# Mask rows through a small stencil, and VectorE making more of the query and key pieces, in an attention and mixture-of-experts kernel

**Trace summary.** How to read it: one execution, slowest core, us unless ns; L and a number is a source line. 1 busy time by engine, 2 the same in 40 slices (tenths; PEclk the granted TensorE clock), 3 DMA queues, 4 the chain that set the end, 5 groups by cost and what they waited for, 6 DMA issues and landing times. The chain is left out here.

```text
span 493.2 us, 8599 instructions
## 1 busy us (share of the span) xinstructions
PE 386.8 (78%) x3151; PEld 219.2 (44%) x3151; DVE 328.4 (67%) x574; ACT 284.1 (58%) x445; POOL 229.8 (47%) x351
## 2 busy tenths in 40 slices
PE   8057996278698886786989999889899888779744
PEld 7044652133243442433747667647557444234212
DVE  3663879757988797782355369553377578885774
ACT  2001446145476576573757768678668867665691
POOL 6485524136777877755000005100004177777771
PEclk9756978767999999995989999999999999997869
DMA  8959459612221272169798677774845493321462
GB/s 138 173 164 236 138 162 381 229 44 86 66 71 45 89 230 72 50 166 300 213 248 217 177 203 208 215 207 131 230 137 174 136 267 88 91 52 48 130 174 62
DMA packets 84482, 77.06 MB, mean 156 GB/s; under 512 B 12280, under 2 KB 74712, under 8 KB 83928
## 3 DMA queue, kind: packets, MB, share of 16 engines
q1 hardware_dynamic: 72336, 59.48, 42.7%
q0 software_dynamic: 5184, 9.28, 7.6%
q10 hardware_dynamic: 6920, 7.74, 5.1%
HBM read 46.03 MB, written 33.56 MB: 161 GB/s over the span
## 5 line engine op out<-in xcount | busy, mean ns | idle before, releaser
L1006 DVE TENSOR_REDUCE row_max<-ring 128x2 f32<-128x1024 f32 (+2 forms) x192 | 192.1, 1039 | 70.3 <-PE ring L700 69.0
L869 ACT ACTIVATE probs<-ring 128x768 f32<-128x768 f32 (+1 forms) x192 | 158.4, 886 | 46.0 <-PE ring L720 44.5
L734 PE MATMUL ring<-probs,v_cols 128*32 128x512 f32 (+3 forms) x1024 | 88.6, 493 | 9.3 <-ACT probs L869 8.6
L720 PE MATMUL ring<-q_strip,k_strip 63*128 63x128 bf16 (+3 forms) x512 | 65.2, 314 | 32.1 <-DMA q_strip<-max_rows 13.2
L700 PE MATMUL ring<-k_strip,q_strip 60*128 60x256 bf16 (+3 forms) x512 | 68.9, 312 | 17.1 <-DVE row_max L1006 6.8
L1201 POOL CAST max_cut<-row_max 128x16 bf16<-128x16 f32 x32 | 8.0, 251 | 148.9 <-DVE row_max L1006 148.8
L1227 POOL DMA_INDIRECT pair_in<-y_rows,place x64 | 63.1, 986 | 27.1 <-issue 16.5
L1214 POOL DMA_INDIRECT slot_rows<-xn,place x64 | 62.8, 981 | 18.6 <-issue 16.0
L734 PEld LDWEIGHTS ring<-probs,v_cols 128*32 128x32 f32 x1024 | 33.0, 121 | 64.8 <-issue 45.2
L876 ACT COPY o_cols<-ring 128x512 f32<-128x512 f32 x32 | 18.7, 586 | 58.5 <-PE ring L734 58.5
L720 PEld LDWEIGHTS ring<-q_strip,k_strip 63*128 63x128 bf16 x512 | 21.1, 96 | 60.5 <-ACT probs L869 19.6
(11 more groups left out here) (139 smaller groups left out, 450.5 us busy)
## 6 DMA issues: line engine op xcount, KB each, us to landing
area<-w_pack SPq DMA_DIRECT2D x39, 321.0 KB, 3.3
q_strip<-q_rows SPq DMA_DIRECT2D x64, 96.0 KB, 3.1
k_strip<-k_rows SPq DMA_DIRECT2D x64, 96.0 KB, 2.9
area<-slot_rows SPq DMA_DIRECT2D x39, 128.0 KB, 4.0
y_rows<-work SPq DMA_DIRECT2D x39, 128.0 KB, 3.1
slot_rows<-pair_in ACTq DMA_DIRECT2D x4, 1024.0 KB, 5.9
q_rows<-pieces SPq DMA_DIRECT2D x8, 384.0 KB, 3.3
k_rows<-pieces SPq DMA_DIRECT2D x8, 384.0 KB
```

Source lines behind the costliest of these rows:

```text
L720: last = mm(ps[:, a, at:at + T - k * P], k_strip[rows, b % 2, pair, k * P:(k + 1) * P], q_strip[rows, b % 2, pair, k * P:T], start=True, s ...
L734: last = mm(ps[32 * r:32 * r + 32, 0, dst:T], v_cols[:, tile, PAIRS * (r % 2) + 2 * g + r // 2, :], probs[:, g % 2, r, src:src + T - dst], ...
L869: activation(probs[:, g % 2, 2 * half:2 * half + 2, OFFSET[j] + lo:OFFSET[j] + T], ps[:, :, lo:T], ACT.Exp, scale=SCALE).then_inc(exp_done, 1)
L1006: reduce(row_max[:, g, i, heads[0]:heads[-1] + 1].rearrange("p (c a) -> p a c", a=2), ps[:, :, 0:each * (i + 1) * P].rearrange("p a (c w) ...
```

**Starting point.**

| | before |
|---|---|
| median of 3 runs | 497.19 us (494.56 to 498.47) |
| the profiled execution | 494.99 us, span 493.2 us |
| TensorE (PE) busy | 386.8 us (78%) |
| VectorE (DVE) busy | 328.4 us (67%) |
| ScalarE (ACT) busy | 284.1 us (58%) |
| GpSimd (POOL) busy | 229.8 us (47%) |
| granted TensorE clock, mean | 0.902 |

**Task.**

```python
xn = _layernorm(x)                        # (8, 512, 128)
q = rope((xn @ wq)); k = rope((xn @ w_down) @ wk_up); v = (xn @ w_down) @ wv_up
scores = where(page[k] <= page[q], q @ k.T / sqrt(8), -big)     # 16 heads
s = softmax(scores) @ v @ wo
logits = silu(xn @ rw1 + rb1) @ rw2 + rb2; w = softmax(top2(logits))
y = xn + sum_e w[e] * (silu(xn @ ew1[e] + eb1[e]) @ ew2[e] + eb2[e])
out = x + s * silu(y)
```

**Change tried.** The mask rows are loaded once per strip half into `stencil` (borrowed from `probs`), 4 small DMAs from GpSimd's queue, which are now the first thing GpSimd does. VectorE copies the stencil to all heads of the even buffers before the norm of batch 0, ScalarE to those of the odd buffers later. The copy covers whole strips. The eight loads of `wo` move from SyncE's queue to ScalarE's, behind these copies. VectorE makes all three pieces for the keys of batch 0 and for queries and keys of batches 1 to 3; GpSimd keeps the queries of batch 0 and batches 4 to 7. The places of the scheduler change.

```diff
+BY_DVE = ((0, 1), (1, 0), (1, 1), (2, 0), (2, 1), (3, 0), (3, 1))
+BY = {(b, w): int((b, w) in BY_DVE) for b in range(B) for w in range(2)}
-AT = dict(proj=(-1.374, -1.577, -0.802, -1.737, -1.522, 5.718), router=(-0.072, 0.22), max=-2.352, max_step=-0.029, neg=-3.845, pv=0.497, stats=-5.45,
-          route=-5.213, burst=(13.429, 0.962), load=1.844, scatter=7 / 3, gather=68 / 3)
-LOOK, DRIFT = 55, 0
+AT = dict(proj=(-0.936, -1.741, 0.075, 0.184, 0.563, 5.713), router=(2.026, 0.05), max=-2.081, max_step=0.037, neg=-7.056, pv=1.198, stats=-3.281,
+          route=-4.646, burst=(12.724, 0.994), load=3.101, scatter=5 / 3, gather=58 / 3)
+LOOK, DRIFT = 100, 0.002
...
+        stencil = probs[:, 0].rearrange("p r c -> p (r c)")[:, 0:T].bitcast(BF16).rearrange("p (w t) -> p w t", w=2)
...
-            for pair in range(PAIRS):
-                sp.dma_start(w_in[2 * D * pair:2 * D * (pair + 1), 3, :], wo.rearrange(
-                    "(a k d) e -> k a d e", a=2, k=PAIRS)[pair]).then_inc(s_rw, 16)
...
+            def strips(b, n):
+
+                act.wait_ge(s_const, 16 * 4)
+                copy(q_strip[:, b], stencil[:, 0, :].unsqueeze(1).to_broadcast([P, PAIRS, T]))
+                copy(k_strip[:, b], stencil[:, 1, :].unsqueeze(1).to_broadcast([P, PAIRS, T])).then_inc(strips_ready[b], 1)
+                for pair in range(PAIRS):
+                    act.dma_start(w_in[2 * D * pair:2 * D * (pair + 1), 3, :], wo.rearrange(
+                        "(a k d) e -> k a d e", a=2, k=PAIRS)[pair]).then_inc(s_wo, 16)
...
                 V.tensor_copy(pieces[:, 0, which, :], roped[:, which, :]).then_inc(hi_ready, 1)
+                if BY[b, which]:
+                    nth = NTH[b, which]
+                    dve.wait_ge(hi_ready, 2 * b + which + 1)
+                    tt(rest[:, which, :], roped[:, which, :], pieces[:, 0, which, :], ALU.subtract).then_inc(rest_ready[1], 1)
+                    dve.wait_ge(rest_ready[1], nth)
+                    V.tensor_copy(pieces[:, 1, which, :], rest[:, which, :]).then_inc(mid_ready[1], 1)
+                    dve.wait_ge(mid_ready[1], nth)
+                    tt(pieces[:, 2, which, :], rest[:, which, :], pieces[:, 1, which, :], ALU.subtract).then_inc(lo_ready[1], 1)
...
             row_stats(0, 0)
+            dve.wait_ge(s_const, 16 * 4)
+            for which, strip in enumerate((q_strip, k_strip)):
+                last = V.tensor_copy(strip[:, 0], stencil[:, which, :].unsqueeze(1).to_broadcast([P, PAIRS, T]))
+            last.then_inc(strips_ready[0], 1)
...
             G = nc.gpsimd
+            pool.wait_ge(stencil_blank, 1)
+            for a in range(2):
+                for which, rows, end in ((0, query_rows, MAX0), (1, key_rows, LAST)):
+                    G.dma_start(stencil[STRIP * a + MASK0:STRIP * a + end, which, :], rows[0:end - MASK0]).then_inc(s_const, 16)
...
-            for a in range(2):
-                for rows, strip, end in ((query_rows, q_strip, MAX0), (key_rows, k_strip, LAST)):
-                    G.dma_start(strip[STRIP * a + MASK0:STRIP * a + end].rearrange("p c h t -> p (c h) t"),
-                                rows[0:end - MASK0].unsqueeze(1).to_broadcast([end - MASK0, 2 * PAIRS, T])).then_inc(s_const, 16)
```

More of the change, by code:

```diff
@@ L61 @@
          "out_cols": 1, "project": 1, "ranks": 1, "slots_in": 2, "layer1": 2, "layer2": 1, "pv": 1}
+BY_DVE = ((0, 1), (1, 0), (1, 1), (2, 0), (2, 1), (3, 0), (3, 1))
+BY = {(b, w): int((b, w) in BY_DVE) for b in range(B) for w in range(2)}
+NTH = {k: sum(BY[other] == BY[k] and other <= k for other in BY) for k in BY}
 SWAP = [i ^ 1 for i in range(32)]
 ENGINES = ("pe", "act", "dve", "sp", "pool")
-AT = dict(proj=(-1.374, -1.577, -0.802, -1.737, -1.522, 5.718), router=(-0.072, 0.22), max=-2.352, max_step=-0.029, neg=-3.845, pv=0.497, stats=-5.45,
-          route=-5.213, burst=(13.429, 0.962), load=1.844, scatter=7 / 3, gather=68 / 3)
-LOOK, DRIFT = 55, 0
+AT = dict(proj=(-0.936, -1.741, 0.075, 0.184, 0.563, 5.713), router=(2.026, 0.05), max=-2.081, max_step=0.037, neg=-7.056, pv=1.198, stats=-3.281,
+          route=-4.646, burst=(12.724, 0.994), load=3.101, scatter=5 / 3, gather=58 / 3)
+LOOK, DRIFT = 100, 0.002
 HELD = {"act": 4, "dve": 3}
@@ L113, in agenda @@
     add(-2, "pe", ("prep", 0, 0), 7.2)
-    add(-2, "dve", ("norm", 0, 0), 7.3)
+    add(-2, "dve", ("norm", 0, 0), 7.6)
     add(-1.95, "dve", ("prep", 0, 0), 1.4, (("pe", ("prep", 0, 0)), 0.1))
@@ L125, in agenda @@
         add((-1.89, -1.88)[k] if k < HALVES else 0.8 * k - 0.4, "act", ("pack", k, 0), (6.0, 4.0)[k] if k < HALVES else 1.3)
+    add(-1.84, "act", ("strips", 1, 0), 7.0, (("pe", ("proj", 0, 1)), 0))
     for b in range(B):
@@ L145, in agenda @@
                 *([(("pe", ("proj", b, 0)), 0)] if which else []),
-                drain_after=[(("pool", ("refine", b - 1, which)), 0.1)] if b else [(("dve", ("prep", 0, 0)), 0)])
+                drain_after=[(("dve", ("split", b - 1, which)) if BY[b - 1, which] else ("pool", ("refine", b - 1, which)), 0.1)] if b
+                else [(("dve", ("prep", 0, 0)), 0)])
         for which in range(2):
-            add(first[3 + which], "dve", ("split", b, which), 1.95, (("dve", ("proj", b, which)), 0.05),
+            add(first[3 + which], "dve", ("split", b, which), 3.8 if BY[b, which] else 1.95, (("dve", ("proj", b, which)), 0.05),
                 *([(("dve", ("split", b, 0)), 0)] if which else []),
                 *([(("sp", ("spread", b - 1, which)), 2.0)] if b else []))
-            add(first[3 + which] + 0.005, "pool", ("refine", b, which), 3.3, (("dve", ("split", b, which)), 0.1))
-            add(first[3 + which] + 0.01, "sp", ("spread", b, which), 0.8, (("pool", ("refine", b, which)), 0.1))
+            if not BY[b, which]:
+                add(first[3 + which] + 0.005, "pool", ("refine", b, which), 3.3, (("dve", ("split", b, which)), 0.1))
+            add(first[3 + which] + 0.01, "sp", ("spread", b, which), 0.8,
+                (("dve", ("split", b, which)) if BY[b, which] else ("pool", ("refine", b, which)), 0.1))
         job(w0 - 0.2, ("values", b, 0), 0.95, "dve", 0.7, (x_t, 0.1), *([(pv_at(w0 - 1), 0.2)] if b else []))
@@ L155, in agenda @@
             at, used = w0 + g, [(pv_at(w0 + g - 2 * NG), 0.2)] if b >= 2 else []
-            add(first[5] + (g if b else 0.01 * g), "sp", ("stack", b, g), 2.6, (("sp", ("spread", b, 1)), 2.2), *used)
+            add(first[5] + (g if b else 0.01 * g), "sp", ("stack", b, g), 2.6, (("sp", ("spread", b, 1)), 2.2),
+                (("sp", ("spread", b, 0)), 2.2), *([(("act", ("strips", 1, 0)), 0.1)] if b == 1 else []), *used)
             for m, (i, heads) in enumerate(MAXIMA):
@@ L224, in agenda @@
             (("act", ("silu_table", NBURST, 0) if b < EARLY else ("end_table", 0, 0)), 0))
-        free = [(("pool", ("refine", B - 1, 1)), 0.1)] if b < NG + 2 else [(("sp", ("spread", B - 1, w)), 2.2) for w in range(2)]
+        free = [(("dve", ("split", B - 1, 1)) if BY[B - 1, 1] else ("pool", ("refine", B - 1, 1)), 0.1)] if b < NG + 2 else [(("sp", ("spread", B - 1, w)), 2.2) for w in range(2)]
         s_at = (("sp", ("s_out", b, 0)), 2.0) if b < B - 1 else (("sp", ("fetch", B - 2, 0)), 0)
@@ L434, in build @@
             sem(n) for n in ("s_x0", "s_x", "s_att_w", "s_kv_w", "s_const", "s_table", "s_rw", "s_pack", "zeroed"))
+        s_wo = sem("s_wo")
         prep_dve, prep_pe, prep_act, prep_pool = sem("prep_dve"), sem("prep_pe"), sem("prep_act"), sem("prep_pool")
@@ L438, in build @@
         x_col_ready, rope_ready, roped_ready = sem("x_col_ready"), sem("rope_ready"), sem("roped_ready")
-        hi_ready, rest_ready, mid_ready, lo_ready = sem("hi_ready"), sem("rest_ready"), sem("mid_ready"), sem("lo_ready")
+        hi_ready, stencil_blank = sem("hi_ready"), sem("stencil_blank")
+        rest_ready, mid_ready, lo_ready = (
+            [sem(f"{name}_{by}") for by in ("pool", "dve")] for name in ("rest_ready", "mid_ready", "lo_ready"))
+        strips_ready = [sem(f"strips_ready{odd}") for odd in range(2)]
         q_in = [[sem(f"q_in{g}_{odd}") for odd in range(2)] for g in range(NG)]
@@ L550, in spread @@
                 into = rows[b].rearrange("h (d s) t -> (h d) s t", s=TERMS)
-                for piece, ready in enumerate((hi_ready, mid_ready, lo_ready)):
+                by, nth = BY[b, which], NTH[b, which]
+                for piece, ready, value in ((0, hi_ready, 2 * b + which + 1), (1, mid_ready[by], nth), (2, lo_ready[by], nth)):
                     to = into[:, slots_of[piece], :]
-                    sp.wait_ge(ready, 2 * b + which + 1)
+                    sp.wait_ge(ready, value)
                     sp.dma_start(to, pieces[:, piece, which, :].unsqueeze(1).to_broadcast(list(to.shape))).then_inc(landed, 16)
@@ L559, in stack @@
                     sp.wait_ge(slot_full, JOB_AT["pv", b - 2, g] + 1)
+                elif g == 0:
+                    sp.wait_ge(strips_ready[b], 1)
                 if g == 0:
@@ L602, in fetch @@
```

(27 more changed lines are left out.)

**Predicted.** The prediction saw the opening bound by a chain of waits up to the first stack, and VectorE busiest in batches 1 to 3. It summed 497 - 5.5 (opening) + 4 (VectorE) - 7 (order) to about 488 us, likely 476 to 499.

**After the run.** Run time went up by 1.7%.

The change made the kernel slower: 502.13 us at the median of 20 runs (497.02 to 505.80), beside 496.09 us before (490.51 to 501.54, 20 runs); the ratio is 1.0167, with a 95% interval of 1.0130 to 1.0204. Ratios here go by fast runs alone, and this one lies a little above that of the medians (1.0122, or 6.0 us), so the loss is put at 6 to 8 us. The profiled execution took 505.8 us (span 504.0 us), the longest of its 20, and that of before 494.99 us, so the two traces lie 10.8 us apart and show more loss than the medians.

The account below looks back on a forecast made before the run.

Parts of the forecast that it names:

- an earlier opening: Opening, before the first heads: output weights off SyncE's queue, keys' pieces on VectorE and tables sooner, counted as 5.5 us gained.
- VectorE's extra work: Batches 1 to 3: six more pairs of pieces on VectorE, 11 us, of which 4 us not hidden.
- the new order of the steps: Experts' bursts 0.7 groups earlier save waits in stages where no engine is full: 7 us gained, the least sure term.
- all that follows with it: Opening: the first spread at 21 to 24 us, 4 to 7 us earlier, moves everything behind it earlier too.
- The keys' pieces: Opening: the keys' last two pieces on VectorE follow their cast by about 1.8 us instead of 4 us.
- limits nothing except by its delay: Batches 1 to 3: GpSimd gives up as many pieces as VectorE takes, 11 us, but only its delay matters there.
- The rival that the prediction named: VectorE's 11 us all on its path, 60 to 180 us, order brings nothing: about 503 us; slower by over 1%: 0.15.

**Why the prediction was wrong.**

The forecast was 488 us with 0.62 for faster; measured were 502.13 us, outside the range of 476 to 499. It was a sum of three terms: an earlier opening, VectorE's extra work and the new order of the steps. The order, counted as a gain, had the wrong sign, and the opening came to nothing.

**The new order, forecast at 7 us gained, lost 5 to 7 us and is the main cause.** The prediction reasoned that earlier bursts of experts save waits where no engine is full. Four combinations of operations and order were compared. With the new operations in the old order the kernel took 1.0023 times the time of before; with the old operations in the new order 1.0375; with both new 1.0167. So the order costs 1.4% with the operations that it was made for (1.0167 over 1.0023, some 7 us; 5.2 us by the mean spans), and 3.75% without them (18.6 us; 16.7 us by the mean spans). The bursts did begin earlier, the first expert's activation at 222.2 instead of 235.4 us, but their last drain came at 398.7 instead of 387.5 us. Nor were waits saved: in the two traces TensorE was idle for 106.4 us before and 104.8 us after, and busy 12.4 us longer. No row of the old trace could price the term: the places of the scheduler are not durations, and it was a hope. Which of the changed places costs the time was not separated.

**Where it loses is shown, the mechanism in part.** Between 182 us and the end of the experts' tiles the changed kernel needs 216.7 instead of 205.5 us for nearly the same products (1487 and 1482); TensorE idles as long (26.7 and 25.9 us) but is busy 10.4 us longer, at a granted clock of 0.92 instead of 0.97. The old operations in the new order show the same there: 222.4 us at a clock of 0.92, where the old order with the new opening has 207.8 us at 0.96. That the clock takes time here, and is not only a companion, is borne out by filling two of TensorE's waits with idle products in the otherwise unchanged new order: 1.0089 instead of 1.0167, so 3.9 of 8 us came back by the ratios, and 2.4 of 6 us by the mean spans, between a third and a half of the loss. TensorE: Matmul & The Clock Gate in the Trainium skill (Part 1: The HAM clock gate) states that activity sets the array's clock, with two levels. The rows of the changed kernel agree: the granted clock was 1.00 in the 9 us up to the end of a wait of 1.70 us, and 0.53 in the 11 us behind it. The reverse test does not add to it: two waits of 2.1 us put into the kernel before brought 3.4 us of half clock each and cost 2.7 us in all, no more than the waits, and over the whole program that kernel had no more low clock than before (104.6 and 105.8 us). The rest of the loss stays open, as the other falls of the clock in the changed kernel were not filled.

**The opening, forecast at 5.5 us gained, brought nothing that can be measured.** The step that failed was that an earlier spread of the query and key pieces to DRAM brings forward "all that follows with it". The first spread did come 7.7 us earlier (20.12 instead of 27.82 us, more than forecast), but the stacking behind it did not move (first stack at 34.92 instead of 34.83 us). The first maxima were reduced 4.2 us earlier (42.56 instead of 46.73 us), and that lead too was gone at the first exponentials (72.6 instead of 72.3 us). As the router of batch 0 also came earlier, ScalarE issued the experts' weights at 19.45 instead of 31.66 us, ahead of the spread, and the keys' rows landed so late that SyncE waited 8.7 instead of 2.7 us. The keys' pieces gained little as well: forecast about 1.8 us behind their cast, VectorE's last two took 2.7 us, as its first subtraction took 1.52 instead of about 0.7 us, and ended at 25.74 us, where GpSimd's had ended at 26.15 us. The opening alone in the old order measured 0.998 (0.9934 to 1.0026) of the time of before. The Trainium skill, in Trainium Kernel Development and Optimization (Key Constraints), says that transfers of all issuing engines run on the same 16 DMA engines and that a second queue saves issue time alone; the trace agrees, as 5.5 us of issue left SyncE's queue and its wait for landing grew by 6 us. That the later landing comes from the experts' weights is read from the order of issue and from what the queues moved (1.80 MB of ScalarE's queue beside SyncE's 1.57 MB between 20 and 35 us; before, 0.05 MB beside 1.58 MB from 27.8 to 35 us), and was not tried by itself.

**VectorE's extra work, forecast at 4 us lost,** had the right sign at most and was small: in the old order the pieces of batches 1 to 3 on VectorE moved the ratio from 0.998 to 1.0023, and the two intervals overlap. What the prediction had wrong is that GpSimd, which gave these pieces up, "limits nothing except by its delay": that holds in the old order, but between 130 and 210 us GpSimd was busy, mostly with scatters, for 63 of 80 us already in the kernel before, and in the new order the same pieces on GpSimd made the kernel 1.0415 times as long as before. TensorE then waited 7.0 us for GpSimd's cuts of the maxima between 150 and 200 us instead of 1.5 us, about half of the difference. The change's move to VectorE is thus a gain of 2.4% inside the new order, and nothing that can be measured outside it.

The rival that the prediction named, that VectorE's 11 us all fall on its path between 60 and 180 us and the order brings nothing, came to 503 us, near the measured time, but by a mechanism that did not happen: with the same work on VectorE in the old order nothing measurable was lost (1.0023), and VectorE's busy time between 60 and 182 us rose by 2.7 us only (98.4 to 101.1 us). That the number was near is chance.

**What to carry to other kernels.**

When a change brings operations and a new order together, run the four combinations with the order frozen, before any reason is sought: here they separated operations that were neutral in the old order from an order that costs time with either set. A saving ahead of a shared resource is only a saving if what else starts earlier with it stays out of its way. And a stage that grows while its busiest engine idles no more than before is to be read by the granted clock of its windows, not by its waits alone.

**What the runs showed of the hardware.**

The eight kernels, each by the mean of the runs that its ratio goes by: the time at the lower clock level, an estimate worked out as 2 x (1 - granted clock) x span of each run, and the span less half of it, which is the span times the granted clock.

| kernel | span us | at low clock us | span less half |
|---|---|---|---|
| before (18 runs) | 493.3 | 105.8 | 440.4 |
| after (19) | 499.3 | 119.6 | 439.5 |
| new operations, old order (7) | 494.1 | 106.2 | 441.0 |
| opening alone, old order (7) | 492.4 | 100.1 | 442.4 |
| old operations, new order (4) | 510.0 | 137.7 | 441.1 |
| pieces on GpSimd, new order (4) | 512.2 | 138.8 | 442.8 |
| after, two waits filled (9) | 496.9 | 111.2 | 441.3 |
| before, two waits added (7) | 495.2 | 104.6 | 443.0 |

Over 20 us of span the last column moves by 3.5 us: in these orders the time and the half of the low clock go together almost one for one. It is a correlation; only the filled waits speak for a cause. That kernels which do the same work differ by 39 us at low clock was not expected.

In the opening, VectorE's three operations on 128x4 numbers took 3.20 to 3.34 us each where the same had taken 0.36 to 0.50 us before. They end as GpSimd's second memset does (8.20 us), which in the new opening lies beside them (timeline of the kernel after); that it holds them up is read from this alone and was not tried:

```profile
4.88 3.34 DVE L992 TENSOR_SCALAR mean<-mv 128x4 f32<-128x4 f32 x1
...
5.03 3.20 DVE L996 TENSOR_TENSOR mv<-mv 128x4 f32<-128x4 f32 x1
...
6.37 1.83 POOL L1276 MEMSET pair_in<- 128x2048 f32 x1
```

The same strip copy of 128x4096 bf16 took 1.22 us on VectorE and 3.60 us on ScalarE.
